# Local attention layers: the norm of the first half moves forward within the seventh block

## What was changed

Within the loop over blocks, each of the three engines gets the steps of half 0's norm at an earlier place. The instructions themselves are the same, and so is their number.

```diff
@@ TensorE, loop over c
                     if c:
                         turned_probs(c - 1)
-                    if c == NB - 1:
-                        variance(0)
                     if c == 0 and below is not None:
                         pe.wait_ge(u_done, lay * (2 * HT) - 1)
                     if c < NB:
                         scores(c)
+                    if c == NB - 2:
+                        centred(0)
                     if c == 0 and below is not None:
                         below[-1](1)
                     if c < NB:
                         values(c)
+                    if c == NB - 2:
+                        variance(0)
                     if c:
                         weighted(c - 1)
...
                     if c + 3 < NB:
                         queries_keys(c + 3)
-                    if c == NB - 2:
-                        centred(0)
                     if c == NB - 1:
                         up(0)
@@ ScalarE, loop over c
-                    if c == NB - 1:
-                        deviations(0)
+                    if c == NB - 2:
+                        centred_squares(0)
                     if c < NB:
                         weights(c, 0)
                         values(c, 0)
                         values(c, 1)
                         weights(c, 1)
+                    if c == NB - 2:
+                        deviations(0)
                     if c == 0 and not first:
                         rounded_h(2)
                     if c + 1 < NB:
                         queries(c + 1)
-                    if c == NB - 2:
-                        centred_squares(0)
@@ VectorE, loop over c
                     if c < NB:
                         maxima(c, 0)
                         maxima(c, 1)
-                    if c == NB - 1:
-                        scaled(0)
                     if c + 2 < NB:
                         rotary(c + 2, 0)
...
                     if c + 1 < NB:
                         keys(c + 1)
+                    if c == NB - 2:
+                        scaled(0)
                     if c + 2 < NB:
                         squared(c + 2, 0)
```

## The computation

```python
def _layer(x, wqkv, qs, ksc, wo, lg, lb, w1, b1, w2, b2):
    h = shift_token(x)
    q, k, v = jnp.split(h @ wqkv, 3, axis=-1)          # 8 heads of 64
    q = l2norm(q) * qs
    k = l2norm(k) * ksc
    q, k = rotary_xpos(q, k)
    o = local_attention(q, k, v)                       # windows of 64, own and previous
    x = x + o @ wo
    h = shift_token(x)
    mu = h.mean(-1, keepdims=True)
    var = h.var(-1, keepdims=True)
    h = (h - mu) / jnp.sqrt(var + 1e-05) * lg + lb
    h = h @ w1 + b1
    a, g = jnp.split(h, 2, axis=-1)
    h = a * jax.nn.gelu(g, approximate=False)
    return x + h @ w2 + b2

x = x + 0.5 * _L0_ffn_ref(_layernorm(x), ...)
x = x + _L0_attn_ref(_layernorm(x), ...)
x = x + 0.5 * _L0_ffn_ref(_layernorm(x), ...)
```

## Where the time went without the edit

| | before |
|---|---|
| median of 3 runs, us | 3411.74 (3408.17 to 3414.51) |
| profiled execution, us | 3403.39 |
| its span, us | 3401.6 |
| PE busy | 2993.3 us, 88% |
| DVE busy | 2065.1 us, 61% |
| ACT busy | 2050.6 us, 60% |
| POOL busy | 768.2 us, 23% |
| chain that ended last | PE 59%, ACT 16%, DVE 14%, issue 9%, POOL 1% |
| mean granted clock of TensorE | 0.959 |

### One profiled run, no edit

How to read it: one execution, slowest core, us unless ns; L and a number is a source line. 1 busy time by engine, 2 the same in 40 slices (tenths; PEclk the granted TensorE clock), 3 DMA queues, 4 the chain that set the end, 5 groups by cost and what they waited for, 6 DMA issues and landing times.

```text
span 3401.6 us, 57502 instructions
## 1 busy us (share of the span) xinstructions
PE 2993.3 (88%) x19008; PEld 1899.6 (56%) x19136; DVE 2065.1 (61%) x3824; ACT 2050.6 (60%) x5037; POOL 768.2 (23%) x652
## 2 busy tenths in 40 slices
PE   6888999889888899988988889998898879999888
PEld 4554555466555555555655555555565545555555
DVE  6665555567665555556766555555667655555566
ACT  5664555567666465656766555555676655555666
POOL 3321101233332111123343110112324310101332
PEclk9999999899899999989989999998998999999899
DMA  2000011000000010000000010100000000110000
GB/s 102 1 1 26 24 32 33 2 1 2 31 1 1 26 33 25 30 2 1 1 30 1 1 32 27 32 24 1 1 2 31 1 4 29 33 31 19 1 1 7
DMA packets 45861, 57.99 MB, mean 17 GB/s; under 512 B 13776, under 2 KB 34896, under 8 KB 45392
## 3 DMA queue, kind: packets, MB, share of 16 engines
q1 hardware_dynamic: 45648, 55.21, 5.3%
HBM read 53.09 MB, written 2.10 MB: 16 GB/s over the span
## 4 chain that ended last, share of the span: by engine, by line
PE 59%; ACT 16%; DVE 14%; issue 9%; POOL 1%; ACTq 0%; DVEq 0%; DMA 0%; SPq 0%
PE psum L591 13%; PE psum L546 5%; ACT psum L745 5%; PE psum L403 4%; PE psum L572 4%; PE psum L370 3%; PE psum L574 3%; PE psum L444 3%; PE psum L454 3%; PE psum L385 3%; PE psum L343 2%; PE psum L317 2%; PE psum L445 2%; PE psum L319 2%; PE psum L318 2%
## 5 line engine op out<-in xcount | busy, mean ns | idle before, releaser
L833 ACT ACTIVATE aprobs<-psum,acol 128x512 f32<-128x512 f32 (+3 forms) x768 | 442.8, 581 | 579.0 <-PE psum L577 387.0
L591 PE MATMUL psum<-aprobs,v 128*128 128x512 f32 (+3 forms) x1536 | 664.3, 514 | 41.7 <-ACT aprobs L833 41.3
L1134 DVE CUSTOM_DVE_ANT_0 junk<-psum,arow 128x128 f32<-128x128 f32 (+7 forms) x512 | 387.5, 758 | 463.8 <-PE psum L548 463.6
L246 POOL TENSOR_TENSOR rot<-rot,tsin 128x512 f32<-128x512 f32 x256 | 327.9, 1281 | 767.6 <-DVE tsin L954 767.6
L274 POOL TENSOR_TENSOR aqm<-aqq,ones 64x512 fp32r<-64x512 f32 x128 | 162.3, 1268 | 1425.8 <-DVE aqq L1107 1425.8
L572 PE MATMUL psum<-aqq,akk 128*128 128x512 f32 (+3 forms) x768 | 483.4, 629 | 0.0
L745 ACT ACTIVATE psum<-psum,negm 128x128 f32<-128x128 f32 x1024 | 355.6, 360 | 81.5 <-DVE negm L965 81.2
L255 POOL TENSOR_TENSOR rot<-rot,rn 128x512 f32<-128x512 f32 x256 | 267.8, 1067 | 247.0 <-ACT rn L730 246.5
L403 PE MATMUL psum<-pt,vw 64*128 64x128 f32 x2048 | 281.1, 283 | 21.8 <-ACT pt L750 21.8
L591 PEld LDWEIGHTS psum<-aprobs,v 128*128 128x128 f32 x1536 | 242.2, 196 | 82.8 <-ACT aprobs L833 49.8
L546 PE MATMUL psum<-akk,aqq 128*128 128x512 f32 (+3 forms) x768 | 249.4, 380 | 42.8 <-DVE mz L1134 34.1
(11 more groups left out here) (125 smaller groups left out, 6087.1 us busy)
## 6 DMA issues: line engine op xcount, KB each, us to landing
arow<-a_rows SPq DMA_DIRECT2D x64, 512.0 KB, 3.9
awq<-a_proj SPq DMA_DIRECT2D x64, 64.5 KB, 1.9
xn<-xt SPq DMA_DIRECT2D x5, 512.0 KB, 3.4
tab<-tables SPq DMA_DIRECT2D x2, 1024.0 KB, 8.5
awv<-a_val SPq DMA_DIRECT2D x32, 64.0 KB, 1.9
abv<-a_bv SPq DMA_DIRECT2D x32, 64.0 KB, 3.9
awo<-a_out SPq DMA_DIRECT2D x32, 64.0 KB, 1.8
out<-x SPq DMA_DIRECT2D x4, 512.0 KB, 2.7
```

What stands on the lines that cost most here:

```text
L246: nc.gpsimd.tensor_tensor(r, r, tsin[:, i, :], ALU.add).then_inc((addq_done, addk_done)[i], 1)
L591: mm(psum[:, 6 + b, q0 - b * HALF:HALF], v[j][:, kb, :], aprobs[:, c % 3, 0:qn], start=(kb == 0), stop=end, skip_group_check=True).then_in ...
L833: fn(aprobs[:, c % 3, 0:qn], psum[:, 4 + c % 2, 0:qn], ACT.Exp, bias=acol[:, j, kb:kb + 1], scale=D ** -0.5).then_inc(ap_done, 1)
L1134: nc.vector.tensor_tensor_reduce(junk[:, n % 2, 0:kn], psum[:, bank:bank + 2, :].rearrange("p a c -> p (a c)")[:, 0:kn] if n >= 4 else psu ...
```

## Measured

Change in run time: +0.92%.

| | before | after |
|---|---|---|
| median, us | 3412.43 (4 runs) | 3443.79 (4 runs, 3440.47 to 3444.59) |
| ratio | | 1.0092 (95% interval 1.0074 to 1.0109) |
| profiled execution, us | 3403.39 | 3440.47 |
| its span, us | 3401.6 | 3438.6 |
| PE / DVE / ACT busy, us | 2993.3 / 2065.1 / 2050.6 | 3025.0 / 2066.7 / 2044.0 |

The kernel became 31.4 us slower, 0.9%. DVE and ACT are as busy as before; PE is busy for 32 us more with the same 19008 matmuls. That, beside the lower mean clock, already says that not all of the loss is waiting.

What follows compares the result with a forecast made beforehand. No engine was taken as full; the block-by-block chain of local attention was the limit. 1.1 + 1.35 - 1.4, about +1.0 us in each of 16 layers, made about +15 us: 3426 us, range 3415 to 3436.

Steps and rivals of the forecast that it cites:

- the norm goes from idle time onto the chain: Seventh block of local attention: square, logarithm and exponential now stand ahead of awaited work; about +1.0 us in each layer.
- the three terms: Seventh block: +1.1 us before the exponentials, +1.35 before the copy of queries, -1.4 between transposes and scores; about +1.0 us.
- the exponentials behind centring and square: Seventh block: exponentials wait for centring matmul (1.02 us) and square (0.66), starting about 104.5 instead of 103.39: +1.1 us.
- logarithm and exponential ahead of the copy of queries: Seventh block, ScalarE: these 1.35 us now precede the copy releasing the first transposes, which start some 2.4 us later.
- given back between transposes and scores: Seventh block's transposes to eighth's scores: without variance matmul and wait for keys, 2.59 us shrinks to 1.1-1.3; about 1.4 back.
- the multiply-add that left VectorE's eighth block: Eighth block: multiply-add becomes free of that block's normalisation, but ScalarE sets the block's end, so nothing was counted.
- nothing changes behind the blocks: After the eighth block: the block's delay of about +1.0 us was simply multiplied by 16 layers, about +15 us.
- The way to the other side: Seventh block: early shift or hidden square leaves +1.35 us against 1.4 and up to 0.3 off: 3407 us; chance of faster 0.07.

## Review

### Why the prediction had the direction right and the size wrong

The prediction was 3426 us, 3415 to 3436; measured were 3443.79 us. The loss is 31.4 us where about 15 were forecast. Some 12 us of it come from the longer chain of waits in the seventh block, as forecast; most of the other 19 come because in seven of the 16 layers TensorE's granted clock now falls to half its rate behind a wait that the change didn't touch.

**Right: the norm goes from idle time onto the chain.** Before the change the square, the logarithm and the exponential on ScalarE ran while that engine waited for TensorE and VectorE. Put into the seventh block, they stand ahead of work that others wait for. That was the prediction's mechanism, and it holds in each of the 16 layers: from the maxima of the seventh block to those of the eighth it took 9.29 us before and 10.06 us after.

**Nearly right: the three terms.** Predicted were +1.1 us for the exponentials behind centring and square; the trace has them start 1.0 us later (104.50 against 103.39 us, less the 0.10 us by which the whole block came later). Predicted were +1.35 us for logarithm and exponential ahead of the copy of queries; the transposes start 2.23 us later in all, so this step added 1.2. Predicted were 1.4 us given back between transposes and scores; it is 1.47 (2.59 us before, 1.12 after). The sum is +0.77 us a layer instead of +1.0, 12.3 us instead of 15. Nothing was counted for the multiply-add that left VectorE's eighth block, and nothing came of it: from the maxima of that block to the end of TensorE's wait behind the last transposes it took 7.68 us before and 7.67 after.

**Wrong: that nothing changes behind the blocks.** The step that failed is the last one of the sum, 16 times the delay of the block: it let everything behind the eighth block follow unchanged, only later. Its work and its order are unchanged, but its clock isn't. Behind the last transposes of the probabilities TensorE waits for ScalarE's table load, its first GELU and the copy of the transposes, in the first layer for 1.36 us before the change and 1.37 after. Before, no fall of the granted clock followed that wait in any layer; after, one follows in seven, each time 1.9 to 2.1 us after the wait has ended. In the first layer, over 12 us that begin 2 us before the wait ends, the clock is 0.72 instead of 1.00, with 61 matmuls done instead of 70 at the same busy time. From the maxima of the eighth block to the next layer these seven layers took 28 us more than before, and the other nine 3 us less. Over the span TensorE ran at 1.2 GHz for 371 us instead of 279 (mean granted clock 0.946 instead of 0.959).

**What shows that this is the cause.** With five useless matmuls put into that wait of 1.37 us in each layer, and nothing else changed, the changed kernel was 14.6 us slower than before instead of 31.4; the falls behind the wait were gone. Layer by layer the two traces say the same: the stretch behind the maxima of the eighth block became 3.3 to 3.4 us shorter in each of the seven layers that had a fall, and stayed the same within 0.1 us in the other nine. In the kernel before, the same five matmuls changed nothing (ratio 1.0000). So of the loss of 31.4 us about 12 are the chain in the seventh block and about 17 come with the lower clock that filling this one wait takes away (23.5 us between the two traces, whose executions lie further apart than the medians). The 2 us that are left can't be told from nothing: the interval of the 14.6 us is 10 to 21.

**What it is not.** Not the moved norm as such: with the norm at its old place and a plain delay of 0.82 us in the seventh block, two useless copies on ScalarE, the kernel was 34.1 us slower, 13 by the delay and 21 beyond it. Not simply more idle time either: delays of two and four times that size cost 25 and 52 us on the chain but only 11 and 12 beyond it, and matmuls put into the idle time that the change had made in the seventh block left the loss at 32.9 us. In the trace of that last kernel only one layer had a fall behind the old wait, and the clock was lost largely at other places behind the blocks, so this wait isn't the only place where a shift can cost clock. Nor is it the length of the wait: in the changed kernel it is 1.35 to 1.37 us in all 16 layers, and seven are followed by a fall and nine aren't. The first local layers of the four sequences do the same work, and three of them have a fall and one hasn't. What is left to differ is when the wait comes. The Trainium skill, in the page "TensorE: Matmul & The Clock Gate", section "Part 1: The HAM clock gate", says that the clock follows recent activity, judged in windows that run freely and don't start anew with the kernel. By that, the same wait can be harmless or not as it comes earlier or later, and the trace of the changed kernel agrees as far as it goes: it has waits of 1.36 us without a fall, and waits of 1.36 us with one. That these windows decide it here is argued, not shown. Which layers are hit, and how much a given delay costs, I can't derive; the times judged likeliest for the two longer delays ahead of their runs were missed by 7 and 12 us.

**The way to the other side** that the prediction named, a square hidden behind the row maxima, didn't come about: ScalarE waited 2.85 us for the centring matmul, and the exponentials started 0.49 us after the square did.

### What to carry to other kernels

Before moving a step forward, ask whether it runs in an engine's idle time now and what stands behind it at the new place: one that is needed late belongs behind the work that others wait for, even when its input is ready. Where TensorE works with short waits at near full load, compare the granted clock and the number of matmuls per stretch, and not only the waits, before and after a change: here more than half of the loss came from a stretch that the change doesn't touch. The mean clock of the whole kernel isn't enough: with the wait filled it was 0.955, which is 307 us at the lower level and 28 more than before the change, and yet hardly any loss beyond the chain was left. To tell a clock's share from a schedule's, put useless matmuls into the suspected wait in both kernels, and a plain delay of the same size into the old one.

### What the runs showed of the hardware

A delay of 0.8 us in each of 16 layers, by the moved norm or by plain copies, cost 31 to 34 us and not 13, and one of 3.3 us a layer cost 64 and not 52. The surcharge was 19 and 21 us for the short delays and 11 and 12 for those two and four times as long, so it doesn't grow with the delay. In the changed kernel the fall of the clock came 1.9 to 2.1 us after the wait that it followed had ended, when TensorE was busy again, so the matmuls that pay for a wait are not those next to it: pairs of matmuls that took 0.33 us took 0.53. Filling the wait gave back 3.3 to 3.4 us for each such fall; 12 us at a mean clock of 0.72 hold 6.7 us at half the rate, which by estimate cost 3.4 us where TensorE has no time to spare.
